# Squares of the first layer norm on VectorE, and the signed Hadamard blocks built ahead of them

**Profiler page.** One profiled execution on the slowest core, in us unless ns is written; L12 is line 12 of the kernel. 1 busy time (PEld: TensorE's weight loads), 2 busy tenths in 40 slices (PEclk: granted clock), 3 DMA queues, 4 the chain that ended last, 5 costly groups with the idle time before them and its releaser, 6 DMA issues.

```text
span 3178.5 us, 28899 instructions; the slowest of 8 cores (3160.9 to 3178.5 us)
## 1 busy us (share of the span) xinstructions
PE 2655.8 (84%) x11068; PEld 1042.8 (33%) x11068; DVE 569.9 (18%) x613; ACT 652.7 (21%) x632; POOL 114.4 (4%) x203
## 2 busy tenths in 40 slices
PE   3999993999899899733199999999999649999970
PEld 1444441222222222200044444444444214444430
DVE  0222220111111111133211111111111230000014
ACT  0000000555556655631000000000000120000010
POOL 1000000000000000000000000000000000000000
PEclk9999996999999999965599999999999879999985
DMA  9348646001010000001554444444444483554526
GB/s 147 72 77 137 113 92 186 13 1 40 1 29 11 1 1 1 1 17 46 159 100 96 92 91 96 87 99 88 95 94 89 109 196 80 119 106 100 113 53 211
DMA packets 120420, 258.75 MB, mean 81 GB/s; under 512 B 34784, under 2 KB 75744, under 8 KB 115168
## 3 DMA queue, kind: packets, MB, share of 16 engines
q0 software_dynamic: 54960, 149.54, 28.1%
q1 hardware_dynamic: 64376, 102.13, 10.3%
q10 hardware_dynamic: 952, 5.24, 0.7%
HBM read 337.19 MB, written 58.72 MB: 125 GB/s over the span
## 4 chain that ended last, share of the span: by engine, by line
PE 78%; DMA 9%; DVE 5%; ACT 4%; issue 2%; another core or an unknown queue 1%; POOL 0%; DVEq 0%; ACTq 0%; SPq 0%; POOLq 0%
PE ps_ug L164 29%; PE ps_y L164 14%; PE ps_ring L164 14%; PE ps_o L404 7%; PE ps_d L400 6%; PE ps_s L164 5%; DMA AR<-scr_f 2%; DMA ARF<-xkvA 2%; DMA ARF<-scr_f 2%; DMA out<-stg_f 1%; ACT AR L456 1%; DMA ARF<-xq 1%; ACT stg_b L456 1%; PE ps_f L164 1%; DVE rowbuf L418 1%
## 5 line engine op out<-in xcount | busy, mean ns | idle before, releaser
L164 PE MATMUL ps_ug<-AR,QSB 128*128 128x512 bf16 x2688 | 590.4, 379 | 0.0
L164 PEld LDWEIGHTS ps_ug<-AR,QSB 128*128 128x128 bf16 x2688 | 263.0, 98 | 317.1
L164 PE MATMUL ps_ug<-AR,WBUF 128*128 128x512 bf16 x1408 | 312.3, 380 | 13.6 <-DMA WBUF<-WgateT 13.6
L164 PE MATMUL ps_s<-QSB,AR 128*128 128x512 bf16 x768 | 238.1, 394 | 79.3 <-DMA AR<-scr_vt 46.7
L748 ACT ACTIVATE stg_b<-ps_ug,sgate 128x1024 bf16<-128x1024 f32 x64 | 71.3, 1114 | 826.0 <-PE ps_ug L164 826.0
L164 PE MATMUL ps_y<-ARF,QSB 128*128 128x512 bf16 x1024 | 226.6, 382 | 4.1 <-issue 4.1
L164 PE MATMUL ps_ring<-ARF,AR 128*128 128x512 bf16 x768 | 170.7, 384 | 55.5 <-DMA ARF<-xkvA 55.5
L400 PE MATMUL ps_d<-AR,ones_b 128*1 128x512 bf16 x512 | 197.7, 386 | 11.0 <-DVE rowbuf L418 11.0
L404 PE MATMUL ps_o<-AR 128*128 128x512 bf16 x512 | 204.1, 399 | 0.0
L456 ACT ACTIVATE AR<-ps_s,biasB_sb 128x1024 bf16<-128x1024 f32 x160 | 177.9, 1112 | 110.1 <-PE ps_o L404 110.1
L164 PEld LDWEIGHTS ps_ug<-AR,WBUF 128*128 128x128 bf16 x1408 | 138.0, 98 | 181.4 <-issue 16.4
(11 more groups left out here) (115 smaller groups left out, 1632.6 us busy)
## 6 DMA issues: line engine op xcount, KB each, us to landing
QSB<-WdownT POOLq DMA_DIRECT2D x16, 2048.0 KB, 16.1
QSB<-WupT POOLq DMA_DIRECT2D x42, 512.0 KB, 5.7
QSB<-WgateT POOLq DMA_DIRECT2D x42, 512.0 KB, 7.6
ARF<-xkvB POOLq DMA_DIRECT2D x8, 2048.0 KB, 20.5
scr_f<-QSB SPq DMA_DIRECT2D x64, 256.0 KB, 2.0
WBUF<-WupT POOLq DMA_DIRECT2D x22, 512.0 KB, 5.5
WBUF<-WgateT POOLq DMA_DIRECT2D x22, 512.0 KB, 7.4
ARF<-xkvA POOLq DMA_DIRECT2D x4, 2048.0 KB, 42.2
```

Source lines behind the costliest of these rows:

```text
L164: return pe_.matmul(out_ap, lhsT, rhs, start=start, stop=stop, skip_group_check=True)
```

**Timings so far.**

| what | us |
|---|---|
| time before, median of 2 runs | 3179.62 (3177.94 to 3181.3) |
| the profiled execution: its own time | 3179.61 |
| the profiled execution: its span on the slowest core | 3178.5 (cores: 3160.9 to 3178.5) |
| TensorE busy in the span | 2655.8 (84%) |
| VectorE, ScalarE busy in the span | 569.9, 652.7 |
| statistics of the first layer norm, first cast to first row operation | 1335.6 to 1367.5 |
| row operations up to the end of the last (L527) | 1367.5 to 1382.5 |
| first product of the column sums (L566) | 1388.7 |
| first scaling of a chunk (L620) | 1397.0 |

**Reference program.**

```python
def _layernorm(x, axis=-1, eps=1e-5):
    m = jnp.mean(x, axis=axis, keepdims=True)
    v = jnp.var(x, axis=axis, keepdims=True)
    return (x - m) / jnp.sqrt(v + eps)
...
def _L0_ffn_ref(...):
        x = fwht(x * SU_ug) / SCALE
        x_up = x @ W_up.T * (Wscale_ug[:INTER] * SCALE)
        x_gate = x @ W_gate.T * (Wscale_ug[INTER:] * SCALE)
        x = jax.nn.silu(x_gate) * x_up
        x = fwht(x * SU_dp) / SCALE
        x = x @ W_down.T * (Wscale_dp * SCALE)
...
x = _layernorm(x + attention(x))
x = _layernorm(x + ffn(x))
```

**Modification.** In `ln_stats` the square of a chunk is a multiply on VectorE where it was an activation on ScalarE; the sums of the cast chunk wait for the cast alone, and the sums of the squares wait for the multiply. Only the first layer norm calls `ln_stats`; the second has its own code. The copy of the signs and the 16 signed Hadamard blocks, VectorE work, are issued ahead of the statistics, where they were issued behind the row operations. TensorE's column sums wait for the blocks, for the row operations, and for ScalarE.

```diff
                 sb = c % 2
                 p.w(ac_, "pe", sq_pe[sb])
                 xcv = p.inc(ac_.copy(xbsls[sb], ch), "ac")
-                acv = p.inc(ac_.activation(sqsls[sb], ch, AF.Square), "ac")
-                p.w(pe_, "ac", acv)
+                p.w(dv_, "pe", sq_pe[sb])
+                p.w(dv_, "dv")
+                dcv = p.inc(dv_.tensor_tensor(sqsls[sb], ch, ch, ALU.mult), "dv")
+                p.w(pe_, "ac", xcv)
                 for half in range(2):
                     inst = mm(ps_sum[:, half * 512:(half + 1) * 512], ones_b[:, :],
                               xbsls[sb][:, half * 512:(half + 1) * 512],
                               c == 0, c == nchunks - 1)
                 p.inc(inst, "pe")
+                p.w(pe_, "dv", dcv)
                 for half in range(2):
                     inst = mm(ps_sq[:, half * 512:(half + 1) * 512], ones_b[:, :],
                               sqsls[sb][:, half * 512:(half + 1) * 512],
@@
+        subf = AR1[:, 18432:18448]
+        p.w(dv_, "dv")
+        p.inc(dv_.tensor_scalar(subf, suug[:, :], 1.0, None, ALU.mult), "dv")
+        for c in range(KC):
+            p.w(dv_, "dv")
+            p.inc(dv_.tensor_scalar(masks[:, c * 128:(c + 1) * 128],
+                                    h128[:, :], suug[:, c:c + 1], None,
+                                    ALU.mult), "dv")
+        dv_hs = p.v("dv")
+
         with nc.psum_tensor("ps_st", [1, 2048], F32) as ps_st:
@@
-                subf = AR1[:, 18432:18448]
-                p.w(dv_, "dv")
-                dsub = p.inc(dv_.tensor_scalar(subf, suug[:, :], 1.0, None,
-                                               ALU.mult), "dv")
-                for c in range(KC):
-                    p.w(dv_, "dv")
-                    p.inc(dv_.tensor_scalar(masks[:, c * 128:(c + 1) * 128],
-                                            h128[:, :], suug[:, c:c + 1], None,
-                                            ALU.mult), "dv")
-                dv_hs = p.v("dv")
                 p.w(pe_, "dv", dv_hs)
+                p.w(pe_, "dv", d5)
+                p.w(pe_, "ac")
                 for c in range(KC):
                     inst = pe_.matmul(ps_bc[0:1, c * 128:(c + 1) * 128],
                                       subf[:, c:c + 1], h128[:, :],
```

**After the run.** The edit hardly moved the run time (-0.26%).

The kernel became slightly faster. The ratio of its times to those of the kernel before is 0.9974, with a 95% interval of 0.9965 to 0.9983; of 3180 us that is 8.3 us, between 5.4 and 11.1. The medians of all executions are 3172.98 us after and 3180.51 us before. In some executions the cores of a die show a lowered clock and the time is some per cent longer; the 19 executions of each kernel without that have medians of 3171.0 and 3180.1 us, and every ratio in this document is one of such executions. The ratio is under the 2% mark, and its interval lies clear of 1.

What follows compares the result with a forecast made beforehand. It took TensorE (84% busy) to bound the kernel; 2.5 us saved in the statistics plus 6.2 us behind the row work gave 8.7 us off 3179.6: 3171 us, between 3165 and 3178.

Steps and rivals of the forecast that it cites:

- The total: Whole kernel: 8.7 us of 3179.6 saved, all in series on the path that sets the end; 3171 us predicted.
- the heavy stages: Parts of the kernel outside the first layer norm's changed work: forecast as not touched by the change.
- The blocks: First layer norm: building 16 signed Hadamard blocks puts 6.2 us before the squares and removes 6.2 us after the rows.
- The statistics: First layer norm: 6.2 + 20.8 + 1.7 + 0.7 = 29.4 us instead of 31.9, 2.5 us saved.
- the loss by TensorE's lower clock: Start of the squares, after the stall: three chunks at 1.88 us instead of 1.30, costing 1.7 us.
- The other side: Clock stays low through the statistics: 36.3 us, eating 4.4 of the 6.2 us; with run drift, 3181 us.
- a drift: Drift of the run, added without a size to the low-clock case to reach 3181 us.
- The price of a square: VectorE in the statistics: 1.22 us per 128x1024 f32 multiply, 1.30 with the step, 20.8 us for 16.

**Why the prediction was right.**

**What made the kernel faster.** The main cause is that the squares of the first layer norm moved from ScalarE to VectorE. ScalarE had done a cast and a square of each chunk one behind the other, with next to no idle time, at 1.89 us a chunk; on two engines the two go side by side, and VectorE's 1.33 us a square set the pace. With that half of the change alone the stretch from the first cast to the first scaling took 52.3 us in the mean of the cores, against 61.4 before and 51.8 with all of the change, and the time ratio was 0.9974, as with all of it. The other half alone, the signed blocks built ahead while ScalarE still squares, took 55.4 us. The two gains by themselves are 9.1 and 6.0 us; together they are 9.6, not 15.1.

**The total.** The forecast was 3171 us, 8.7 us under the time before. Measured were 8.3 us, with an interval of 5.4 to 11.1 that is too wide to judge the terms by, so that the closeness of the two is partly luck. The stretch judges them: 9.6 us, of which 3.6 in the statistics (forecast 2.5) and 6.0 behind the row operations (forecast 6.2). The reasoning that this work lies in series on the path to the end, and that the heavy stages before and behind are untouched, held: behind the first scaling the cores took 1774.6 to 1788.6 us after and 1775.9 to 1785.4 before, which is their usual spread.

**The blocks.** The forecast counted the signed blocks twice: as 6.2 us in front of the squares and as 6.2 us saved behind the row operations. Both were right in kind and close in size. Behind the row operations 6.0 us went away (21.2 to 15.2 us), and 6.0 us passed from the first cast until the first square (1328.2 to 1334.2). A kernel that builds the blocks twice in front lengthened the stretch from 51.8 us to between 57.8 and 58.4, so nothing hides them there. The consequence was in the sum but not said: once the squares are on VectorE, moving the blocks is worth about half a microsecond (52.3 against 51.8 us; 0.2 to 1.0 by core), although the same move with the squares left on ScalarE gains 6.0 us (61.4 to 55.4).

**The statistics.** They were forecast at 29.4 us and took 28.3. The mis-sized term is the loss by TensorE's lower clock, put at 1.7 us for three chunks; VectorE was held up 0.3 us beyond the usual step, once. The forecast let TensorE set the pace for three chunks. But the casts of the first two chunks and TensorE's two products on the first were done under the blocks, VectorE squared the next chunks into the second buffer while TensorE caught up, and the clock rose 4.2 to 4.7 us after the first square. That is one execution: with the blocks built twice the clock rose after 5.1 to 7.3 us and the statistics differed by 0.6 us between the cores. The other terms: blocks 6.0 us instead of 6.2, squares 21.2 instead of 20.8 (1.33 us each instead of 1.30, without a step behind the last; the trace before already showed the step, 1.7 us of idle time before VectorE's 16 blocks, or 0.1 us to each instruction), and 0.8 instead of 0.7 from the last square to the first row operation. Together 6.0 + 21.2 + 0.3 + 0.8 = 28.3 us.

**The other side.** By the forecast a clock that stays low through the statistics would have made them 36.3 us. Even so its own sum leaves a gain, 6.2 less 4.4 us, and the 3181 us rested on a drift that it didn't price. The clock climbed in every kernel tried; with the squares on VectorE it stood at 1.00 within 7.3 us of the first square on all cores, even in the kernel with the blocks built twice, where TensorE had only two products in the 12 us before. The price of a late climb was 0.8 us, between two cores of the kernel with only the squares moved.

**The price of a square.** It was taken from a multiply that read PSUM, 1.22 us; the square read SBUF twice and took 1225 ns. The Trainium skill, in "VectorE: DVE Perf Modes", section "The TRN2 errata — SBUF-src ops pay a fixed extra latency per instruction", gives (N + 151)/0.96 ns for an f32 add of two tensors; for the multiply of N = 1024 here that makes an estimate of 1224 ns, and the trace agrees.

**What to carry to other kernels.**

Two changes on the same engine's queue need not add: an operation moved from behind a serial section into idle time is a gain only while that time stays idle. Here the same change filled VectorE's idle time with squares, and 6.0 us of gain became 0.5. And compare a small change stage by stage on all cores: before and after, the stretch agreed to 0.1 us between cores, while their spans differed by 18 us and the page's difference came right only by chance.

**What the runs showed of the hardware.**

ScalarE's instructions overlap a little and VectorE's, which wait for the one before, do not. A cast followed a square 0.95 us after its start though each takes about 1.05 us; squares on VectorE take 1.225 us and start 1.33 us apart. So the same square costs VectorE 40% more of its time than it had cost ScalarE, and the change gains only by having two engines. How much of VectorE's step is the wait that the kernel puts before each square isn't shown: no run leaves it out. The Trainium skill, in "ScalarE: Activation LUTs", section "What ACT_TABLE_LOAD costs", states that back-to-back activations overlap by about 93 ns, and the trace agrees (1.05 less 0.95).

TensorE's clock climbed at different moments on cores that ran the same instructions in the same execution: in the kernel with only the squares moved it averaged 0.74 on one core and 0.54 on another over the first 7.5 and 7.8 us, and over all eight the rise came 3.8 to 7.2 us after the first square. It cost up to 0.8 us only where TensorE was near the pace; before the change, at ScalarE's pace, the rise came 5.6 to 7.3 us after the first cast and the statistics took 31.9 to 32.0 us on every core.
